# The product for B, C and dt: weights as the loaded operand on four column tiles, then one small product that adds and turns

## The chip, the cores and the metric

One Trainium2 chip, of which the kernel uses one core. The metric is the device time of one launch in microseconds. The kernel before takes 2164.77 us, the median of three runs from 2162.27 to 2166.21.

## The reference

The input is 32 sequences of 128 tokens with 512 channels, and a style vector for each sequence. Two layers follow one another, each with a residual sum.

- The first is attention with 16 heads of 32 channels, with weights that the style scales.
- The second is a selective scan. Its input is projected to 1024 inner channels and 1024 gate channels; the inner half goes through a convolution of four taps, SiLU and a layer norm.

What the change touches stands in these lines of the second layer, with 1024 inner channels and a state of 16:

```python
xc = silu(conv(xr) + b_conv)
mu, var = xc.mean(-1), xc.var(-1)
xn = (xc - mu) / sqrt(var + 1e-5) * ln_g + ln_b
Bm, Cm, dt = split(xn @ W_xproj.T, 3, axis=-1)      # 16 columns each
dt = tanh(dt @ W_dt.T + b_dt) * 0.01
Bd = Bm * minimum(norm(xn), 1.0)
# scan over tokens: h = clip(h * Ad + Bd * xt, -10, 10); yt = Ct . h
```

The result is y times SiLU of the gate, projected back to 512 channels and added to the input. Everything is float32.

## The kernel before, in words

**Staging.** The work of one sequence is spread over several iterations of an outer loop of 44 (`ITERS`). In iteration i the layer norm of sequence i runs (`L_LN`), the attention of sequence i-1 (`L_ATT`), the inner projection, convolution and SiLU of sequence i-2 (`L_INN`), the coefficients B, C and dt of sequence i-3 (`L_COEF`), and from iteration 11 on the scan, which takes 16 tokens of eight sequences at once (`L_SCAN`), with its output from iteration 12 on (`L_OUT`). So the inner part is active in iterations 2 to 33, once for each sequence. Iterations 2 to 10 have it without the scan, 11 to 33 with it, and 34 to 43 are scan and output alone.

**Order.** Each iteration has 16 slots. Every engine has its own program: for each slot it calls the stages in a fixed order, and each stage issues what it has in that slot. Nothing is reordered at run time; a wait holds all that stands behind it on its engine. VectorE takes, in a slot, scan, coefficients, output, gates, layer norm, attention, inner; ScalarE begins each slot with the scaling of a block for the scan (line 448); TensorE goes quad (the scan's readout, line 929), gates, attention, inner, coefficients, output, layer norm; SyncE issues all DMAs.

**PSUM banks.** `BANKS` lists, for each of the six shared banks, who holds it and in which order within an iteration. `begin(name, n)` makes TensorE wait until all earlier holders have been emptied; `filled` and `emptied` give the semaphore and count with which others wait for the holder.

**The place of the change.** In slot 12 TensorE turns the inner activations `xc` (channels on partitions, eight chunks of 128 channels by 128 tokens) to token order, banks `c0` and `c1`. In slot 14 (line 910) it forms `proj`: for each chunk the 128 by 128 activations are the loaded operand and the 128 by 48 weights `w_x` the moving one, eight products summed in bank ps2. The norm's gain, its offset, its mean and `W_dt` have been folded into `w_x` and `w_x0` at the start. VectorE reads `proj` in slot 15 (line 725), after the first half of the normalization (line 721), scales it with the reciprocal standard deviation from GpSimd (lines 371 and 373) and adds `w_x0`. In the next iteration VectorE finishes the normalization (line 731), GpSimd gives the norm (lines 378 and 380), VectorE scales B (line 736), and TensorE turns the three coefficients in slot 6 (line 918, bank ps2), which ScalarE reads (lines 514 and 515).

**Around it on TensorE:** slot 12 the transposes of `xc` (line 826), slot 13 the attention's second product `pv` on column tiles of 32 (line 881) and half of the output projection (line 956), slot 14 `proj` and then the other half (line 956), slot 15 the attention's output projection `w` (line 833) and the transposes of the next input `xnT` (line 826), then slot 0 of the next iteration with the last quad (line 929). Before iteration 12 there is no output projection, so `w` follows directly on `proj`. VectorE's slot 0 has, from iteration 12 on, the state kept over a block border (line 617), a scan step (line 630), line 731 and the second residual (line 690).

**At the start** SyncE issues nine small loads (line 257) ahead of the large weights, and the engines wait for all nine (`MISC`).

Of the kernel before, what the change touches and what calls it, by code (L numbers as in the profile page):

```python
# [5 lines left out]
NB, T, H = 32, 128, 512  # L6
HEADS, DH = 16, 32
CI, DS = 1024, 16
P = 128
HM, CM = H // P, CI // P  # L10
# [9 lines left out]
L_LN, L_ATT, L_INN, L_COEF = 0, 1, 2, 3  # L20
L_DER, L_SCAN, L_OUT = 2 + GB, 3 + GB, 4 + GB
ITERS = NJ + L_OUT
SLOTS = 16
# [6 lines left out]
BANKS = {  # L30
    "pa": [("q", L_ATT), ("xr0", L_INN), ("v", L_ATT), ("g1", L_SCAN), ("out", L_OUT)],
    "pi": [("k", L_ATT), ("xr1", L_INN), ("g0", L_SCAN), ("u", L_ATT), ("w", L_ATT)],
    "ps0": [("s0", L_ATT), ("vT", L_ATT), ("p0", L_ATT), ("pv", L_ATT)],
    "ps1": [("s1", L_ATT), ("p1", L_ATT), ("xnT", L_LN)],
    "ps2": [("x1oT", L_SCAN), ("s2", L_ATT), ("coefT", L_COEF), ("z0", L_OUT), ("p2", L_ATT), ("c0", L_INN), ("proj", L_INN)],
    "ps3": [("x1T", L_INN), ("s3", L_ATT), ("z1", L_OUT), ("p3", L_ATT), ("c1", L_INN)],
}
BANK = {name: bank for bank, held in BANKS.items() for name, _ in held}
# [3 lines left out]
def active(i, lag):  # L42
    return 0 <= i - lag < NB
# [20 lines left out]
def build(nc, a):  # L64
# [4 lines left out]
    ACT = mybir.ActivationFunctionType  # L69
# [4 lines left out]
    def sb(name, shape, dtype=f32):  # L74
        return ctx.enter_context(nc.sbuf_tensor(name, shape, dtype))

    def sem(name):
        return ctx.enter_context(nc.semaphore(name))

    with ctx:  # L80
# [7 lines left out]
        w_out = sb("w_out", [P, CM, H])  # L88
        w_x = sb("w_x", [P, CM, 3 * DS])
        w_x0 = sb("w_x0", [P, 3 * DS])  # L90
        rows = sb("rows", [P, 3, CI])
        ident = sb("ident", [P, P])
        mask = sb("mask", [P, 4, 32])
        cvec = sb("cvec", [P, CM, 7])
        table = sb("table", [P, NB, NF])
        small = sb("small", [DS, 2])
# [17 lines left out]
        xc = sb("xc", [P, CM, T])  # L114
# [14 lines left out]
        proj = sb("proj", [P, 3 * DS])  # L129
# [21 lines left out]
        bank = {name: ctx.enter_context(nc.psum_tensor(name, [P, 512], f32)) for name in BANKS}  # L151

        def flat(ap):
            return ap.rearrange("p m t -> p (m t)")
# [14 lines left out]
        fold = xr[:, 2, 8:40]  # L169
# [19 lines left out]
        full = {name: sem(f"{name}_full") for name in BANKS}  # L189
        free = {name: sem(f"{name}_free") for name in BANKS}  # L190
# [45 lines left out]
        s_tg = sem("tanh_gate_ready")  # L236
        s_z = sem("z_ready")
        s_out = sem("result_stored")
        MISC = 9

        block = ctx.enter_context(nc.Block())

        def filled(name, n):
            return full[BANK[name]], nth[name, n] + 1

        def emptied(name, n):
            return free[BANK[name]], nth[name, n] + 1
# [5 lines left out]
        @block.sync  # L253
        def _(sp):
            for dst, name in ((cond_t, "cond_t"), (cvec[:], "cvec"), (w_x[:], "w_x"), (w_xdt, "w_xdt"), (w_dt, "w_dt"),
                              (small[:], "small"), (fold, "fold"), (ident[:], "ident"), (mask[:], "mask")):
                sp.dma_start(dst, a[name]).then_inc(s_misc, 16)
            sp.dma_start(x_tok[:], a["x"][0]).then_inc(s_x, 16)
            sp.dma_start(s1_res[:], a["cond"][0:1, 0:H].broadcast_to([P, H])).then_inc(s_x, 16)
# [164 lines left out]
        def _(act):  # L424
            act.wait_ge(s_misc, 16 * MISC)
            nc.scalar.activation(cond_sq, cond_t.rearrange("p k b -> p (k b)"), ACT.Square).then_inc(s_sq, 1)
# [23 lines left out]
            def kept(name, n, dst, src):  # L450
                act.wait_ge(*filled(name, n))
                nc.scalar.activation(dst, src, ACT.Copy).then_inc(free[BANK[name]], 1)  # L452
# [27 lines left out]
            def inner(s, m):  # L480
                if s == 3:
                    if m > L_SCAN - L_INN:
                        act.wait_ge(*emptied("g1", m - (L_SCAN - L_INN) - 1))
                    act.wait_ge(s_x1st, 64 * m)
                    kept("x1T", m, x1_tok[:], bank["ps3"][:])
                if s in (4, 8):
                    hh = s // 4 - 1
                    if hh == 0 and m:
                        act.wait_ge(*filled("proj", m - 1))
                    act.wait_ge(*emptied(f"xr{hh}", m))  # L490
                    for c in range(4 * hh, 4 * hh + 4):
                        last = nc.scalar.activation(xc[:, c, :], xr[:, c, 3:3 + T], ACT.Identity,  # L492
                                                    bias=cvec[:, c, 4:5], scale=cvec[:, c, 3:4])
                    last.then_inc(s_c3, 1)
                if s in (8, 11):
                    hh = s // 11
                    act.wait_ge(s_cv, m * 24 + 12 * hh + 12)
                    act.wait_ge(s_sl, m * 2 + hh)
                    nc.scalar.activation(th[:], xc[:, 4 * hh:4 * hh + 4], ACT.Tanh, scale=0.5).then_inc(s_th, 1)
                if s == 13:  # L500
                    if m:
                        act.wait_ge(s_xst, 64 * m)
                    for hh in range(2):
                        kept(f"c{hh}", m, xn_tok[:, H * hh:H * hh + H], bank[BANK[f"c{hh}"]][:])

            def coefficients(s, c):
                if s == 1:
                    act.wait_ge(s_xn2, c + 1)
                    act.wait_ge(*filled("proj", c))
                    nc.scalar.activation(flat(xc[:]), xn_tok[:], ACT.Square, accum_out=norm[:, 0:1]).then_inc(s_ss, 1)  # L510
                if s == 7:
                    act.wait_ge(*filled("coefT", c))
                    act.wait_ge(s_rst, 16 * c)
                    nc.scalar.activation(raw[:, 0:2, :], chunks(bank["ps2"][0:DS, 0:2 * T], 2), ACT.Copy)
                    nc.scalar.activation(dt_t[:], bank["ps2"][0:DS, 2 * T:3 * T], ACT.Tanh, bias=small[:, 0:1]).then_inc(free["ps2"], 1)
# [37 lines left out]
        def _(dve):  # L553
# [19 lines left out]
            nc.vector.memset(ones16[:], 1.0)  # L573
            dve.wait_ge(s_misc, 16 * MISC)
            dve.wait_ge(s_dtw, 1)
# [205 lines left out]
        def _(pe):  # L781
            pe.wait_ge(s_misc, 16 * MISC)
            for k in range(CM):
                last = nc.tensor.matmul(bank["pi"][:, 96 + DS * k:96 + DS * k + DS], w_xdt[:, P * k:P * k + P], w_dt,
                                        start=True, stop=True)
# [26 lines left out]
            for j, src in enumerate((wg_sum, wb_sum)):  # L812
                last = nc.tensor.matmul(bank["pi"][:, 48 * j:48 * j + 48], ones, src, start=True, stop=True)
# [6 lines left out]
            def begin(name, n):  # L820
                pe.wait_ge(free[BANK[name]], nth[name, n])
# [66 lines left out]
            def layer_norm(s, n):  # L888
                if s == 15:
                    pe.wait_ge(s_xn, n + 1)  # L890
                    transposes("xnT", n, lambda j: x_tok[:, P * j:P * j + P])

            def inner(s, m):
                if s == 2:
                    pe.wait_ge(*emptied("w", m))
                    transposes("x1T", m, lambda j: x1_t[:, j, :])
                if s == 3:
                    if m == 0:
                        pe.wait_ge(s_win, 16)
                    by_channel("xr0", m, w_in, 0, x1_t)  # L900
                if s == 5:
                    by_channel("xr1", m, w_in, H, x1_t)
                if s == 12:
                    for hh in range(2):
                        pe.wait_ge(s_sl, m * 2 + hh + 1)
                        transposes(f"c{hh}", m, lambda j: xc[:, 4 * hh + j, :])
                if s == 14:
                    begin("proj", m)
                    for k in range(CM):
                        last = nc.tensor.matmul(bank[BANK["proj"]][:, 0:48], xc[:, k, :], w_x[:, k, :], start=(k == 0), stop=(k == CM - 1))  # L910
                    last.then_inc(full[BANK["proj"]], 1)

            def coefficients(s, c):
                if s == 6:
# [45 lines left out]
            for i in range(ITERS):  # L960
                for s in range(SLOTS):
                    if s == 0 and active(i, L_OUT):
                        quad(i - L_OUT, QUADS - 1)
                    if s in (4, 8, 12) and active(i, L_SCAN):
                        quad(i - L_SCAN, s // 4 - 1)
                    if active(i, L_SCAN):
                        gates(s, i - L_SCAN)
                    if active(i, L_ATT):
                        attention(s, i - L_ATT)
                    if active(i, L_INN):  # L970
                        inner(s, i - L_INN)
                    if active(i, L_COEF):
                        coefficients(s, i - L_COEF)
                    if active(i, L_OUT):
                        output(s, i - L_OUT)
                    if active(i, L_LN):
                        layer_norm(s, i - L_LN)

# [48 lines left out]
```

## Time and profile before

| | |
|---|---|
| median of three runs | 2164.77 us (2162.27 to 2166.21) |
| the profiled execution | 2170.38 us, its span 2168.6 us |
| TensorE busy | 1907.0 us, 88% of the span, mean granted clock 0.954 of full |
| VectorE busy | 1686.0 us, 78% |
| ScalarE busy | 1159.3 us, 53% |
| GpSimd busy | 558.9 us, 26% |
| DMA | 63.7% of 16 engines on the main queue, 171 GB/s |

The profile is of one execution. A busy share says how long an engine had something in it, not that it set the time; the chain that ended last, followed backwards from the last instruction, says that.
### The profile page before, as it was taken

What the parts mean: (1) busy time and instruction counts of PE and PEld (TensorE: products, weight loads), DVE (VectorE), ACT (ScalarE), POOL (GpSimd) and SP (SyncE); (2) the same over time, 40 slices, a digit from 0 to 9 for tenths busy, and PEclk for the clock granted to TensorE, in tenths of its full rate; (3) what the DMA queues carried; (4) which work ended last, traced back from release to release, by engine and by line L of the source; (5) the groups of instructions that cost most, each with busy time, mean ns of one, the idle gap of its engine ahead of it and who ended that gap; (6) DMA issues with size and microseconds to landing.
All of it is one profiled execution on the core that took longest, in us unless ns stands there. A gap on an engine that the chain in (4) does not pass through costs nothing.

```text
span 2168.6 us, 36662 instructions
## 1 busy us (share of the span) xinstructions
PE 1907.0 (88%) x13764; PEld 1314.1 (61%) x13764; DVE 1686.0 (78%) x2843; ACT 1159.3 (53%) x2416; POOL 558.9 (26%) x486
## 2 busy tenths in 40 slices
PE   5888888898999999999999999999999976776767
PEld 4877778776676666666667666666666642222222
DVE  3556565689888888889988888888888887777774
ACT  4234333465555566666666655556665655545543
POOL 1122212223322322232233333323223222122121
PEclk9999899999999999999999999999999998888887
DMA  6011011167777676777766677767767779999995
GB/s 277 21 55 35 31 31 57 33 169 194 195 195 193 182 188 180 190 198 196 193 187 191 186 195 195 192 188 187 188 179 187 196 193 243 238 229 245 235 228 130
DMA packets 128016, 369.97 MB, mean 171 GB/s; under 512 B 27216, under 2 KB 28240, under 8 KB 126944
## 3 DMA queue, kind: packets, MB, share of 16 engines
q1 hardware_dynamic: 127840, 367.63, 63.7%
q8 instruction: 110, 1.80, 0.4%
q14 instruction: 66, 0.54, 0.1%
HBM read 333.23 MB, written 34.34 MB: 169 GB/s over the span
## 4 chain that ended last, share of the span: by engine, by line
PE 54%; issue 19%; DVE 14%; ACT 8%; POOL 3%; DMA 2%; SPq 1%; POOLq 0%; ACTq 0%; DVEq 0%
PE pi L833 17%; PE pa L833 10%; PE pa L956 8%; DVE ring L630 5%; PE ps L826 5%; PE pa L840 5%; DVE xc L705 4%; PE py L929 4%; PE ps L910 3%; ACT xc L492 2%; ACT prob L473 2%; PE ps L858 2%; PE ps L881 1%; DVE x_t L674 1%; POOL zb L397 1%
## 5 line engine op out<-in xcount | busy, mean ns | idle before, releaser
L630 DVE CUSTOM_DVE_ANT_0 ring<-ring,xb,top 128x1024 f32<-128x1024 f32 x512 | 734.2, 1434 | 60.1 <-ACT xb L448 49.2
L448 ACT ACTIVATE xb<-xb,bq 128x1024 f32<-128x1024 f32 x512 | 586.9, 1147 | 334.3 <-DMA xb<-xn_d 306.2
L929 PE MATMUL py<-ring,c_bd 128*32 128x512 f32 x2048 | 277.4, 664 | 126.5 <-DVE ring L630 126.5
L364 POOL TENSOR_TENSOR prob<-prob,rinv 128x512 f32<-128x512 f32 x128 | 134.1, 1051 | 601.1 <-DVE rinv L667 601.1
L705 DVE SCALAR_TENSOR_TENSOR xc<-xr,cvec,xc 128x128 f32<-128x128 f32 x768 | 261.6, 407 | 0.6 <-ACT xc L492 0.5
L833 PEld LDWEIGHTS pi<-xn_t,w 128*128 128x128 f32 x2048 | 245.7, 199 | 14.5 <-issue 10.0
L833 PE MATMUL pi<-xn_t,w 128*128 128x128 f32 x2048 | 248.7, 282 | 3.3 <-DVE x_t L690 3.3
L956 PE MATMUL pa<-w_out,z_t 128*128 128x512 f32 x512 | 241.2, 618 | 0.0
L929 PEld LDWEIGHTS py<-ring,c_bd 128*32 128x32 f32 x2048 | 57.5, 116 | 269.8 <-issue 176.3
L473 ACT ACTIVATE prob<-ps,nmax 128x128 f32<-128x128 f32 x512 | 177.3, 356 | 5.9 <-DVE nmax L662 5.9
L956 PEld LDWEIGHTS pa<-w_out,z_t 128*128 128x128 f32 x512 | 96.6, 198 | 119.4 <-issue 119.4
L492 ACT ACTIVATE xc<-xr,cvec 128x128 f32<-128x128 f32 x256 | 105.1, 482 | 76.1 <-DVE xr L698 76.1
L371 POOL TENSOR_SCALAR rstd<-mv 128x1 f32<-128x1 f32 x32 | 40.0, 1251 | 373.4 <-DVE mv L718 373.4
L833 PE MATMUL pa<-xn_t,w 128*128 128x128 f32 x1024 | 122.9, 279 | 9.7 <-ACT xn_t L452 9.7
L452 ACT ACTIVATE xn_t<-ps 128x512 f32<-128x512 f32 x32 | 19.1, 596 | 207.9 <-PE ps L826 207.9
L833 PEld LDWEIGHTS pi<-q_t,w 128*128 128x128 f32 x1024 | 120.0, 194 | 11.1 <-issue 10.0
L833 PEld LDWEIGHTS pa<-xn_t,w 128*128 128x128 f32 x1024 | 119.0, 195 | 12.3 <-ACT xn_t L452 12.3
L404 POOL TENSOR_TENSOR zb<-zb,gate 128x512 f32<-128x512 f32 x64 | 108.0, 1695 | 68.0 <-DVE zb L755 68.0
L840 PE MATMUL pi<-w_in,x1o_t 128*128 128x512 f32 x256 | 122.7, 624 | 1.9 <-DVE xr L698 1.9
L833 PE MATMUL pi<-x_t,w_in 128*128 128x128 f32 x1024 | 122.8, 278 | 0.0
L833 PE MATMUL pi<-q_t,w 128*128 128x128 f32 x1024 | 121.7, 278 | 0.8 <-DVE q_t L653 0.8
L350 POOL TENSOR_TENSOR x_tok<-x_tok,s_res 128x512 f32<-128x512 f32 x32 | 51.6, 1613 | 270.2 <-DMA s_res<-in_cond 270.2
(128 smaller groups left out, 2900.5 us busy)
## 6 DMA issues: line engine op xcount, KB each, us to landing
xb<-xn_d SPq DMA_DIRECT2D x512, 512.0 KB, 5.6
xn_d<-xn_tok SPq DMA_DIRECT2D x128, 128.0 KB
zb<-xn_d SPq DMA_DIRECT2D x32, 512.0 KB, 5.3
x_tok<-in_x SPq DMA_DIRECT2D x32, 256.0 KB, 2.6
s_res<-in_cond SPq DMA_DIRECT2D x32, 256.0 KB, 4.4
s_res<-in_x_t SPq DMA_DIRECT2D x32, 256.0 KB, 8.2
x_d<-thg SPq DMA_DIRECT2D x128, 64.0 KB
x_o<-x_d SPq DMA_DIRECT2D x32, 256.0 KB, 4.8
```

Source lines behind the costliest of these rows:

```text
L364: nc.gpsimd.tensor_tensor(prob[:, j], prob[:, j], rinv[:, 4 * j:4 * j + 4, None].to_broadcast([P, 4, T]), ALU.mult).then_inc(s_pr, 1)
L404: nc.gpsimd.tensor_tensor(zb[:, r], zb[:, r], gate[:, r], ALU.mult).then_inc(s_z, 1)
L448: nc.scalar.activation(xb[buf][:], xb[buf][:], ACT.Copy, scale=bq[e % 2][:, s:s + 1]).then_inc(s_u, 1)
L473: last = nc.scalar.activation(prob[:, j, m, :], chunks(bank[f"ps{j}"][:])[:, m, :], ACT.Exp, bias=nmax[:, col:col + 1], accum_out=rsum[:, ...
L492: last = nc.scalar.activation(xc[:, c, :], xr[:, c, 3:3 + T], ACT.Identity, bias=cvec[:, c, 4:5], scale=cvec[:, c, 3:4])
L630: nc.vector._custom_dve(bass.dve_ops.TENSOR_ADD_SAT, out=ring[:, entry(j, s), :], in0=ring[:, entry(j, s - 1), :], in1=xb[step % XBUF][:], ...
L705: nc.vector.scalar_tensor_tensor(out=xc[:, c, :], in0=xr[:, c, k:k + T], scalar=cvec[:, c, k:k + 1], in1=xc[:, c, :], op0=ALU.mult, op1=AL ...
L826: last = nc.tensor.transpose(bank[BANK[name]][:, P * j:P * j + P], src(j), ident[:])
L833: last = nc.tensor.matmul(bank[BANK[name]][:, P * m:P * m + P], weights[:, k, col + P * m:col + P * m + P], src[:, k, :], start=(k == 0), ...
L840: last = nc.tensor.matmul(bank[BANK[name]][:], src[:, k, :], weights[:, k, col:col + H], start=(k == 0), stop=(k == HM - 1))
L929: last = nc.tensor.matmul(py[32 * col:32 * col + 32, H * half:H * half + H], c_bd[j % 2][:, s, :], ring[:, entry(j, s), H * half:H * half ...
L956: last = nc.tensor.matmul(bank["pa"][:], z_t[:, k, :], w_out[:, k, :], start=(k == 0), stop=(k == CM - 1))
```

## The change

The eight products with the activations loaded become sixteen with the weights loaded: 128 by 32 weights, four column tiles of the array, the activations as the moving operand of 128 columns. Column tiles 0 and 1 take `w_x` columns 0 to 31, tiles 2 and 3 columns 16 to 47; tiles 0 and 2 sum chunks 0 to 3, tiles 1 and 3 chunks 4 to 7. The result `pp` (128 by 128, the transposed halves) is copied to SBUF (`proj_p`) by ScalarE in slot 14. One product with `proj_p` loaded and a constant 128 by 48 matrix `unite` moving adds the halves and brings them back to token order. It stands in a new slot 16: after all else of slot 15 on TensorE, so behind `w` and `xnT`. `pp` takes the place of `proj` in bank ps2, `proj` moves to the end of ps0, and a tenth small load brings `unite`.

```diff
-    "ps0": [("s0", L_ATT), ("vT", L_ATT), ("p0", L_ATT), ("pv", L_ATT)],
+    "ps0": [("s0", L_ATT), ("vT", L_ATT), ("p0", L_ATT), ("pv", L_ATT), ("proj", L_INN)],
-    "ps2": [... ("c0", L_INN), ("proj", L_INN)],
+    "ps2": [... ("c0", L_INN), ("pp", L_INN)],
+        unite = sb("unite", [P, 3 * DS])
+        proj_p = sb("proj_p", [P, T])
-        MISC = 9
+        MISC = 10
# SyncE, small loads
-                              (small[:], "small"), (fold, "fold"), (ident[:], "ident"), (mask[:], "mask")):
+                              (small[:], "small"), (fold, "fold"), (unite[:], "unite"), (ident[:], "ident"), (mask[:], "mask")):
# ScalarE, inner: before the next xc is written (s == 4)
-                        act.wait_ge(*filled("proj", m - 1))
+                        act.wait_ge(*filled("pp", m - 1))
# ScalarE, inner, new
+                if s == 14:
+                    if m:
+                        act.wait_ge(*filled("proj", m - 1))
+                    act.wait_ge(*filled("pp", m))
+                    nc.scalar.activation(proj_p[:], bank[BANK["pp"]][:, 0:T], ACT.Copy).then_inc(free[BANK["pp"]], 1)
# ScalarE, coefficients (s == 1)
-                    act.wait_ge(*filled("proj", c))
+                    act.wait_ge(*filled("pp", c))
# TensorE, inner
                 if s == 14:
+                    begin("pp", m)
+                    for k in range(4):
+                        for col in range(4):
+                            c = DS * (col // 2)
+                            last = nc.tensor.matmul(bank[BANK["pp"]][32 * col:32 * col + 32, 0:T], w_x[:, 4 * (col % 2) + k, c:c + 32],
+                                                    xc[:, 4 * (col % 2) + k, :], start=(k == 0), stop=(k == 3))
+                    last.then_inc(full[BANK["pp"]], 1)
+                if s == 16:
+                    pe.wait_ge(*emptied("pp", m))
                     begin("proj", m)
-                    for k in range(CM):
-                        last = nc.tensor.matmul(bank[BANK["proj"]][:, 0:48], xc[:, k, :], w_x[:, k, :], start=(k == 0), stop=(k == CM - 1))
-                    last.then_inc(full[BANK["proj"]], 1)
+                    nc.tensor.matmul(bank[BANK["proj"]][:, 0:48], proj_p[:], unite[:], start=True, stop=True).then_inc(full[BANK["proj"]], 1)
# TensorE, end of each iteration, after all slots
+                if active(i, L_INN):
+                    inner(SLOTS, i - L_INN)
# host
+        "unite": np.concatenate([np.eye(32, 48)] * 2 + [np.eye(32, 48, DS)[:, :] * (np.arange(32)[:, None] >= DS)] * 2).astype(np.float32),
```

## Rows read from the trace of the kernel before

**Rows 1.** The page: the span, and the chain that ended last, by engine.
```profile
span 2168.6 us, 36662 instructions
PE 54%; issue 19%; DVE 14%; ACT 8%; POOL 3%; DMA 2%; SPq 1%; POOLq 0%; ACTq 0%; DVEq 0%
```

**Rows 2.** The chain in order of time, iterations with scan: start us, us, what.
```profile
1021.09 1.06 PE ps L826 x8
...
1079.56 1.06 PE ps L826 x8
1080.62 1.01 PE ps L881 x32
1081.63 3.63 PE pa L956 x8
1085.26 1.72 PE ps L910 x16
1086.98 3.50 PE pa L956 x8
1090.48 3.57 PE pi L833 x32
1094.05 0.44 PE ps L826 x4
```

**Rows 3.** Groups of instructions, line 910: busy us, mean ns, then idle before.
```profile
L910 PE MATMUL ps<-w_x,xc 128*128 128x48 f32 x512 | 61.2, 273 | 0.0
```

**Rows 4.** The chain in order of time, an iteration without scan.
```profile
146.09 1.92 PE ps L910 x16
148.01 3.64 PE pi L833 x32
```

**Rows 5.** Timeline from 1090 to 1105 us: start us, us, engine, line, [idle before].
```profile
1090.52 0.69 DVE L758 SCALAR_TENSOR_TENSOR x_o<-pa,x_o 128x512 f32<-128x512 f32 x1 [3.39 <-PE pa L956]
1092.32 0.26 DVE L725 SCALAR_TENSOR_TENSOR proj<-ps,rstd,w_x 128x48 f32<-128x48 f32 x1
...
1094.59 0.60 ACT L452 ACTIVATE xn_t<-ps 128x512 f32<-128x512 f32 x1 [7.48 <-PE ps L826]
...
1099.38 2.31 POOL L350 TENSOR_TENSOR x_tok<-x_tok,s_res 128x512 f32<-128x512 f32 x1 [8.25 <-DMA s_res<-in_cond]
...
1100.54 0.69 DVE L653 TENSOR_TENSOR q_t<-pa,table 128x512 f32<-128x512 f32 x1
1101.15 1.62 DVE L630 CUSTOM_DVE_ANT_0 ring<-ring,xb,top 128x1024 f32<-128x1024 f32 x1
...
1103.47 1.27 POOL L404 TENSOR_TENSOR zb<-zb,gate 128x512 f32<-128x512 f32 x1
1103.54 1.24 DVE L736 TENSOR_SCALAR proj<-proj,norm 128x16 f32<-128x16 f32 x1 [0.77 <-POOL norm L380]
...
1104.35 3.74 PE L833 MATMUL pa<-x_t,w_in 128*128 128x128 f32 x32
```

**Rows 6.** Line 736 over the whole span: duration ns min/median/max.
```profile
L736 DVE TENSOR_SCALAR proj<-proj,norm x32: 221/1232/1246, 114.3 to 1794.3; 128x16 f32<-128x16 f32 x32
```

**Rows 7.** Waits from 580 to 1690 us: total, times, longest us.
```profile
ACT raw L514 <- PE ps L918: 22.5, 19, 1.5
```

**Rows 8.** Timeline of ScalarE at 1528 us.
```profile
1527.91 0.37 ACT L514 ACTIVATE raw<-ps 16x256 f32<-16x256 f32 x1 [0.58 <-PE ps L918]
```

**Rows 9.** Timeline of iteration 11, the first with scan.
```profile
504.02 0.60 PE L826 MATMUL ps<-ident,x_tok 128*128 128x128 f32 x4
...
505.77 0.27 DVE L725 SCALAR_TENSOR_TENSOR proj<-ps,rstd,w_x 128x48 f32<-128x48 f32 x1 [0.44 <-POOL rstd L373]
```

**Rows 10.** Timeline of iteration 32.
```profile
1735.52 0.26 DVE L725 SCALAR_TENSOR_TENSOR proj<-ps,rstd,w_x 128x48 f32<-128x48 f32 x1
```

**Rows 11.** The chain in iteration 32.
```profile
1730.17 3.52 PE pa L956 x8
```

**Rows 12.** The DMA issues of SyncE at the start.
```profile
4.44 0.43 SPq L257 DMA_DIRECT2D mask<-in_mask  x1
```

More of the change, by code:

```diff
@@ L32 @@
     "pi": [("k", L_ATT), ("xr1", L_INN), ("g0", L_SCAN), ("u", L_ATT), ("w", L_ATT)],
-    "ps0": [("s0", L_ATT), ("vT", L_ATT), ("p0", L_ATT), ("pv", L_ATT)],
+    "ps0": [("s0", L_ATT), ("vT", L_ATT), ("p0", L_ATT), ("pv", L_ATT), ("proj", L_INN)],
     "ps1": [("s1", L_ATT), ("p1", L_ATT), ("xnT", L_LN)],
-    "ps2": [("x1oT", L_SCAN), ("s2", L_ATT), ("coefT", L_COEF), ("z0", L_OUT), ("p2", L_ATT), ("c0", L_INN), ("proj", L_INN)],
+    "ps2": [("x1oT", L_SCAN), ("s2", L_ATT), ("coefT", L_COEF), ("z0", L_OUT), ("p2", L_ATT), ("c0", L_INN), ("pp", L_INN)],
     "ps3": [("x1T", L_INN), ("s3", L_ATT), ("z1", L_OUT), ("p3", L_ATT), ("c1", L_INN)],
@@ L238, in build @@
         s_out = sem("result_stored")
-        MISC = 9
+        s_pp = sem("proj_parts_kept")
+        MISC = 10
         block = ctx.enter_context(nc.Block())
```

## The prediction

> **What bounds the kernel now.** I read the page first: the span, and the chain that ended last, where TensorE holds 54% [rows 1]. A share over the whole span mixes stages, so the chain in order of time comes next. With the scan running it repeats every 58.47 us: the transposes of `xc` start at 1021.09 and again at 1079.56 [rows 2]. From there it stays on TensorE, piece against piece, through `pv`, half of the output projection, line 910, the other half, `w` and `xnT` [rows 2], and it leaves TensorE only at the transposes of the coefficients in the next iteration's slot 6, for which ScalarE waits at line 514 [rows 7]. So in these iterations what TensorE saves in slot 14 shortens the loop, until ScalarE or VectorE would be late at line 514. Without the scan (iterations 2 to 10) line 910 lies in the chain as well, directly ahead of `w` [rows 4].
>
> How late can the others be? ScalarE waited at line 514 22.5 us over 19 iterations, 1.18 on average [rows 7]. It gets there after VectorE has fed it, so a delay of VectorE in the iteration's first half has about that much room; the smallest wait is 0.58 [rows 8]. That room decides this prediction.
>
> **The product itself.** Line 910 takes 1.72 us between the two halves of the output projection [rows 2]: 16 records, so 0.1075 us each, at 48 columns moved; 512 records are 32 times this [rows 3]. The new `pp` has 16 products of 128 by 32 weights and 128 moved columns on four column tiles. Line 881 has exactly this shape and count (32 records) and takes 1.01 us in the chain [rows 2]. What a change between whole array and column tiles costs is read from the same rows: the half projection after line 881 takes 3.63 us, the one after line 910 3.50, so leaving costs 0.13.
>
> - Iterations 12 to 31: before 1.72 + 3.50 = 5.22, after 1.01 + 3.63 = 4.64, a saving of 0.58 us.
> - The small product behind `xnT`: two records at 0.1075, 0.22 us, in the open since the quad follows. Net 0.36 us for each of 20 iterations.
> - Iterations 2 to 10: before 1.92 + 3.64 = 5.56 [rows 4], which has the change of mode ahead of line 910 (0.20 over the 1.72). After, `pp` follows `pv` in the same mode and pays no entry: `w`, 16 products of 128 moved columns on the whole array, takes 3.57 us [rows 2], and four tiles side by side a quarter of it, 0.89 (line 881's 1.01 is this and 0.12 of entry). Then `w` at 3.64 + 0.13. That is 4.66, a saving of 0.90 us. The small product falls into TensorE's wait for ScalarE's copy of `xnT` (that copy alone is 0.60 [rows 5]) and costs nothing. Nine iterations give 8.1 us.
>
> The bounds of `pp`: not under that 0.89; and 3.57 if the tiles took turns, which would cost 32 x 2 us, but line 881, with other operands in every tile, shows that they do not. I take its 1.01.
>
> The Trainium skill, "TensorEngine Tiling (Array Packing)", section Tiling Modes, says that changing the tiling mode drains the engine, which speaks against putting a tiled product between two untiled ones. Behind the row above, the drain is the 0.13 us on leaving and the like on entering; both stand in the sum, and the page has no price of its own.
>
> **ScalarE's copy** of 128 by 128 costs between 0.37 us (line 514's 16 by 256 [rows 8]) and 0.60 (128 by 512 [rows 5]); I take 0.4. ScalarE now waits in slot 14 for `pp`, and behind it stand two scalings of blocks for the next scan steps. It then has nothing until `xnT`, for which it sits idle 7.48 us [rows 5]; the wait and the copy fit in that, and the scan steps in question come after it. I count zero; without this cover ScalarE's work behind it would start up to 5.65 us later (1.01 + 3.63 + 1.01, from the end of the transposes to the end of `pp`). The small product waits for the copy, which is done during the 3.50 us of the half projection.
>
> **The move of the small product** is the real risk. VectorE's line 725 needs `proj`. Before, it ran at 1092.32, 1.80 us after line 758 began at 1090.52 [rows 5], which is released by the output projection. Afterwards the output projection ends at 1090.48 - 0.58 = 1089.90; `w` (3.57), `xnT` (0.44) and the small product (0.22) end at 1094.13, and with the 0.04 that lay between the projection's end and line 758, line 725 starts at 1094.17. VectorE is held for 1.85 us, and behind line 725 stand line 617, a scan step, lines 731, 690, the next scan steps and `q`.
>
> What gives way: line 736 sat idle 0.77 us for GpSimd's norm, and then took 1.24 us beside a GpSimd operation of 1.27 that began 0.07 earlier [rows 5], while alone it takes 0.22 [rows 6]. So of 1.85 us, 0.77 is absorbed for sure if GpSimd's norm is on time (its line 350 waits for a DMA started by `xnT`, which comes earlier now), and up to another 1.0 if line 736 escapes the collision. VectorE is behind by 0.1 to 1.1 us at line 736, by collisions moved elsewhere up to 1.4; I take the middle, 0.8. Line 514 becomes late by this, less its own wait, and the loop changes by the larger of that and -0.36. With waits spread from 0.58 to the mean of 1.18 and above, most iterations keep the full 0.36 at a delay of 0.8, a few lose up to 0.2: I take 20 x -0.27 = -5.4 us. At 0.2 of delay it is -7.2, at 1.4 it is 20 x (1.4 - 1.18) = +4.4.
>
> The Trainium skill, "SBUF — State Buffer", on the shared port pair, says that VectorE and GpSimd take it exclusively and the loser is blocked for the whole instruction. Behind line 736's two durations, the trace agrees. By the rule a delayed VectorE can also meet line 350, and lose; that is the third rival.
>
> **Single places.** Iteration 11: line 725 starts at 505.77 after a wait for GpSimd, and `xnT` began at 504.02 [rows 9], so the product is there in time; but the chain is GpSimd's, gain 0. Iteration 32 has no `xnT`: the output projection ends at 1733.69 - 0.58 = 1733.11 [rows 11], `w` and the small product at 1736.90, against line 725 at 1735.52 [rows 10]; VectorE's chain goes through it: +1.4. Iteration 33 has no `w` either: -0.6. At the start the tenth load adds an issue of 0.43 us [rows 12] in front of the large weights: +0.5. `x1oT` no longer waits for line 725, nothing gained there but in iteration 33.
>
> **Sum:** -8.1 - 5.4 + 1.4 - 0.6 + 0.5 = -12.2 us. The profiled execution took 2170.38 (its span 2168.6 of rows 1, 1.8 around it) and lies 5.6 above the median of 2164.77. I carry the difference over: 2152.6 us.
>
> **The rivals.**
>
> - The late `proj` takes the place of what TensorE saved: VectorE is 1.4 us behind in every iteration with scan, nothing absorbed at line 736's collision. -8.1 + 4.4 + 1.3 = -2.4: 2162 us. For it: VectorE has hardly a gap there, and GpSimd must run its operations somewhere. Against: the waits of rows 7.
> - The change does less than it says: `pp` costs what line 910 did, 1.72, because each tile's weights and moved columns come from other places. The tiled product then saves nothing, the extra steps stay: 20 x (0.13 + 0.22) + 1.3 = +8, and about 0 in iterations 2 to 10: 2173. Against it: line 881 in rows 2 has other operands for every tile too.
> - Slower, by one mechanism: VectorE's scan step of slot 1, shifted by 1.85, starts at the moment GpSimd takes line 350 (1.27 us at least, 2.31 in rows 5 where GpSimd was the loser), loses, and is behind by 1.85 - 0.77 + 1.27 = 2.35, with the other collision still there. `q` then leaves bank pa at 1100.54 + 0.69 + 1.85 + 1.27 = 1104.35, and TensorE, which wants it at 1104.35 - 0.36 = 1104.0 [rows 5], waits too. The loop changes by 2.35 - 1.18 = +1.17: -8.1 + 23.4 + 1.3 = +16.6, 2181 us. It makes the kernel slower from a delay of 1.52 us at line 514 on (20 x 0.34 outweighs the 6.8 gained elsewhere). Against it: line 350 waits for its DMA, which now comes earlier than the shifted step, and GpSimd lost in rows 5.
>
> **How the numbers follow.** Forecast 0.57, the first rival 0.20, `pp` at its old price 0.07, slower 0.10, the remaining 0.06 a gain beyond 16 us or other. About 0.2%, 4.3 us, is what a measurement of this kernel can tell from no change. Faster by more holds the forecast, the small rest and a part of the first rival: 0.68. Within 0.2%: 0.18. Slower: 0.14. The range goes down to -8.1 - 7.2 - 0.6 and 1.9 more for collisions that fall away, 2147, and up to 2166, which takes in the first rival.
>
> **What would show it.** `pp` at 1.0 us in the chain, the half projection behind it at 3.63; the product on TensorE behind `xnT` at 0.22. Line 725 with a new wait of about 2.4 us for TensorE after line 721 (1.85, and the 0.58 by which line 758 is earlier). The period of 58.47 at 58.1 to 58.2; without scan, line 910's and `w`'s 5.56 us at 4.66. Line 514's waits shorter, near 0.3. The forecast is wrong if line 514 no longer waits for TensorE, if line 690 or 653 releases TensorE, or if ScalarE's scalings hold up scan steps in slots 15 and 0.

## The result and the profile after

The changed kernel takes 2144.14 us (median of four runs, 2142.95 to 2146.30) against 2165.49 for the kernel before (2162.27 to 2171.11). The ratio is 0.9895, with a 95% interval of 0.9877 to 0.9912: 1.0% faster. The forecast was 12.2 us less, 2152.6 us; the measurement is 21.4 us less, and it lies 2.9 us below 2147, the low end of the range. The direction was right, and so was the mechanism on TensorE; the size was not. Most of the miss lies in the last stretch, to which the forecast gave nothing but 0.6 us.

The page of the kernel after: the span, busy times of the engines, the chain by engine, and what the main DMA queue did (packets, MB, share of 16 engines).

```profile
span 2141.2 us, 37910 instructions
PE 1879.6 (88%) x14340; PEld 1284.2 (60%) x14340; DVE 1673.1 (78%) x2843; ACT 1165.8 (54%) x2448; POOL 566.6 (26%) x486
PE 54%; issue 18%; DVE 14%; ACT 8%; POOL 3%; DMA 2%; SPq 0%; POOLq 0%; DVEq 0%; ACTq 0%
q1 hardware_dynamic: 127984, 367.66, 62.8%
```

TensorE still has 54% of the chain, as in [rows 1]. The chain in order of time, in an iteration with scan (start us, us, what), answers to [rows 2]:

```profile
1005.31 1.06 PE ps L834 x8
...
1063.37 1.06 PE ps L834 x8
1064.43 1.01 PE ps L889 x32
1065.44 3.63 PE pa L972 x8
1069.07 1.01 PE ps L921 x32
1070.08 3.63 PE pa L972 x8
1073.71 3.57 PE pi L841 x32
1077.29 0.44 PE ps L834 x4
1077.72 0.16 PE ps L927 x2
```

`pp` is line 921, the small product line 927. `pp` takes 1.01 us and the half projection behind it 3.63, both as the sum had them; the small product takes 0.16 and not 0.22. The period is 58.06 us here (1005.31 to 1063.37) where it was 58.47.

The same view without scan, which answers to [rows 4]: 0.87 + 3.78 = 4.65 us where it was 5.56.

```profile
101.05 0.87 PE ps L921 x32
101.92 3.78 PE pi L841 x32
```

The timeline of VectorE and ScalarE behind it answers to [rows 5], and the last two rows, line 744 over the whole span (min/median/max ns) and the waits from 570 to 1670 us, to [rows 6] and [rows 7]:

```profile
1070.21 0.28 ACT L512 ACTIVATE proj_p<-ps 128x128 f32<-128x128 f32 x1 [4.00 <-PE ps L921]
...
1073.75 0.69 DVE L766 SCALAR_TENSOR_TENSOR x_o<-pa,x_o 128x512 f32<-128x512 f32 x1 [2.81 <-PE pa L972]
...
1078.00 0.27 DVE L733 SCALAR_TENSOR_TENSOR proj<-ps,rstd,w_x 128x48 f32<-128x48 f32 x1 [1.97 <-PE ps L927]
...
1088.48 0.22 DVE L744 TENSOR_SCALAR proj<-proj,norm 128x16 f32<-128x16 f32 x1
```
```profile
L744 DVE TENSOR_SCALAR proj<-proj,norm x32: 220/223/1243, 112.2 to 1774.5; 128x16 f32<-128x16 f32 x32
```
```profile
ACT raw L522 <- PE ps L934: 12.9, 18, 0.9
```

VectorE now waits 1.97 us for the small product before line 733 (725 before), and ScalarE's copy costs 0.28 us inside its idle time. Line 744 (736 before) no longer waits for GpSimd in these iterations, and mostly no longer runs beside it: its median is 0.223 us where it was 1.232. ScalarE's wait at line 522 (514 before) is 0.72 us on average, and was 1.18.

**Where the time went.** Three profiles of either kernel give the stretches between the first records of line 910 (921 after), in iterations 2, 11, 12, 32 and 33. The means in us:

| stretch | before | after | change | forecast |
|---|---|---|---|---|
| start to iteration 2 | 103.5 | 103.3 | -0.2 | +0.5 |
| iteration 2 to 11 | 396.0 | 386.4 | -9.6 | -8.1 |
| iteration 11 to 12 | 59.6 | 60.2 | +0.5 | 0 |
| iteration 12 to 32 | 1169.5 | 1162.0 | -7.5 | -5.4 |
| iteration 32 to 33 | 49.6 | 50.5 | +0.9 | +1.4 |
| iteration 33 to the end | 388.4 | 381.9 | -6.4 | -0.6 |
| sum | 2166.5 | 2144.2 | -22.3 | -12.2 |

The sums are the means of three spans each. The surplus over the forecast, 10.1 us, is in three places: 1.5 us without scan, 2.1 with scan, and 5.8 in the last stretch, where the forecast took off 0.6 us for iteration 33 and nothing else; the other stretches add 0.7. All terms but the last stretch together miss by 4.3 us, which would have left the time inside the range.

### The profile page after: what moved, and what is told of

Read it like the earlier page. It is cut to its first block, busy times and chain, and to the rows that moved or that the text cites. A ratio compares the mean times of both kernels' runs of the same rounds, so it can differ in the third digit from the quotient of the medians.

```text
span 2141.2 us, 37910 instructions
## 1 busy us (share of the span) xinstructions
PE 1879.6 (88%) x14340; PEld 1284.2 (60%) x14340; DVE 1673.1 (78%) x2843; ACT 1165.8 (54%) x2448; POOL 566.6 (26%) x486
## 3 DMA queue, kind: packets, MB, share of 16 engines
q8 instruction: 115, 1.88, 0.4%
## 4 chain that ended last, share of the span: by engine, by line
PE 54%; issue 18%; DVE 14%; ACT 8%; POOL 3%; DMA 2%; SPq 0%; POOLq 0%; DVEq 0%; ACTq 0%
PE pi L841 18%; PE pa L841 10%; PE pa L972 8%; DVE ring L638 5%; PE pa L848 5%; PE ps L834 5%; DVE xc L713 4%; PE py L945 4%; ACT xc L495 2%; ACT prob L476 2%; PE ps L866 2%; PE ps L889 2%; DVE x_t L682 1%; PE ps L921 1%; POOL zb L400 1%
## 5 line engine op out<-in xcount | busy, mean ns | idle before, releaser
L407 POOL TENSOR_TENSOR zb<-zb,gate 128x512 f32<-128x512 f32 x64 | 123.7, 1940 | 76.6 <-DVE zb L763 76.6
L841 PE MATMUL pa<-x_t,w_in 128*128 128x128 f32 x1024 | 119.7, 275 | 0.0
L841 PEld LDWEIGHTS pi<-x_t,w_in 128*128 128x128 f32 x1024 | 116.7, 192 | 4.6 <-issue 0.8
```

Source lines behind the costliest of these rows:

```text
L407: nc.gpsimd.tensor_tensor(zb[:, r], zb[:, r], gate[:, r], ALU.mult).then_inc(s_z, 1)
L841: last = nc.tensor.matmul(bank[BANK[name]][:, P * m:P * m + P], weights[:, k, col + P * m:col + P * m + P], src[:, k, :], start=(k == 0), ...
```

## The experiments

In the expectations under "The last stretch", the stretch behind the last line 910 is given about 11.2 us too short, in every kernel alike, because it was counted from a time base that starts earlier than the span; the differences are not touched by this.

**The clock in the iterations without scan.** TensorE waits there for ScalarE's `v_tok`. These rows of before, in time order on TensorE, have the wait of 4.61 us and what follows it: `u` (32 records of line 833) takes 5.17 us, where a group of the same size takes 3.74 in the same view in [rows 5].

```profile
133.72 1.12 PE L826 MATMUL ps<-ident,v_tok 128*128 128x128 f32 x4 [4.61 <-ACT v_tok L452]
134.63 1.91 PE L826 MATMUL ps<-ident,prob 128*128 128x128 f32 x8
136.34 5.17 PE L833 MATMUL pi<-xn_t,w 128*128 128x128 f32 x32
```

The granted clock falls from 2.4 to 1.2 GHz around the end of such a wait, between 2.1 us before it and 0.7 us after it in six profiles, and rises again 3.4 or 6.8 us later. From iteration 2 to 11 either kernel has eight waits of 4.6 us. In the kernel before five of them have the longer stretch at 1.2 GHz, 44.4 us in all, in each of three profiles; in the changed one two or three have it, 34.1, 37.5 and 37.5 us. Two kernels fill the wait.

```diff
+                if s == 7 and early(n + L_ATT):        # TensorE, attention
+                    for _ in range(16):
+                        nc.tensor.matmul(py[:, 0:P], ident[:], ident[:], start=True, stop=True)
```

In the kernel before:

> The kernel before, with 16 dummy products of 128 by 128 (into py, which nobody reads before iteration 11) in slot 7 of iterations 1 to 10, where TensorE waits about 4.6 us for ScalarE's v_tok. Theory C (clock): the part of the surplus in iterations 2 to 10 came from TensorE's granted clock: 44.4 us at half clock between the first line 910 and that of iteration 11 before, 34.1 us after, and an iteration with 3.4 us more of it is 1.2 to 1.4 us longer. Then filling the gap keeps the clock up, the nine steps shrink from 396.3 - 50.7 - ... to 41.0 or so each, and the kernel gets 9 to 18 us faster: 2148 to 2156. Rival D: the surplus is work that the change takes off the chain and that the sum missed; then the filler does nothing to the steps (42.4 to 43.8 stay) or makes them longer, 2163 to 2175.

In the changed kernel:

> The changed kernel with the same 16 dummy products. Theory C: with the clock up in both, the step of an iteration without scan differs from that of e1 by what the product saves alone, 0.9 us (0.8 to 1.0), 8 us over nine, and not by the 10.6 us measured without filler; time 2144 - 14 = about 2130 to 2137. Rival D: the difference between the two stays 10.6 us or more over these nine steps, and the time stays at 2144 or above.

Measured: 2148.68 us (2146.76 to 2152.01), ratio 0.9928 (0.991 to 0.9946), and 2132.72 us (2126.53 to 2137.55), ratio 0.9851 (0.9824 to 0.9878). The wait is now 1.05 us in the first of them, and no stretch at 1.2 GHz is left in iterations 2 to 11 in either:

```profile
132.53 3.74 PE L866 MATMUL py<-ident 128*128 128x128 f32 x32
137.31 0.66 PE L826 MATMUL ps<-ident,v_tok 128*128 128x128 f32 x4 [1.05 <-ACT v_tok L452]
137.81 1.04 PE L826 MATMUL ps<-ident,prob 128*128 128x128 f32 x8
```

The transposes of `prob` behind the wait take 1.04 us where they took 1.91.

The view of busy times by stretch has PEclk, the granted share, behind the engines. Before, and before with the dummy products:

```profile
103.00:450.00 347.00, 291.03 (x2566) 264.06 (x2566) 202.74 (x490) 126.60 (x432) 70.23 (x88) 0.94 0.15 45
```
```profile
103.00:450.00 347.00, 318.42 (x2967) 290.31 (x2968) 214.90 (x506) 134.16 (x444) 76.21 (x94) 1.00 0.17 50
```

Iterations 2 to 11 take 380.4 us (from 396.0) and 372.3 (from 386.4). The first eight of the nine steps from one iteration to the next are 41.3 us each, and 40.4 in the changed kernel, without the alternation between 42.4 and 43.8 (the ninth, into iteration 11, is 50.2 and 49.3). With the clock up in both, the two kernels differ by 8.2 us over this stretch, 0.91 for each of nine iterations: that is the forecast's 0.90. The other 1.5 us of the 9.6 go away with the half-clock time, so they came from the clock. Theory C holds. Why the changed kernel meets the longer stretch less often was not tested. 160 products that nobody reads, 16 in each of ten iterations, are worth 11 to 17 us here.

**Does the late `proj` cost anything?** The small product goes ahead of `w` from iteration 12 on.

```diff
+                    if s == 15 and active(i, L_INN) and i >= L_OUT:    # ahead of attention(s, ...)
+                        inner(SLOTS, i - L_INN)
...
-                if active(i, L_INN):
+                if active(i, L_INN) and i < L_OUT:
                     inner(SLOTS, i - L_INN)
```

> The changed kernel with the small product moved ahead of w from iteration 12 on (before that it stays where the change has it). Theory A (the late proj is absorbed): line 733 no longer waits for TensorE 2.0 us, but line 744 collides with GpSimd again and takes 1.24 us in place of 0.22; the period with scan stays at 58.05 within 0.05, iteration 32 gets back about 1.1 us; time 2142 to 2144. Rival B (the late proj eats part of the gain): the period falls to 57.9 or less, over 3 us in all, time 2140 or less.

Measured: 2142.48 us (2139.53 to 2144.15), ratio 0.99 (0.9881 to 0.9919). The stretch from 12 to 32 takes 1162.3 us against 1162.0; iteration 32 gets back 0.5 us, half of what was expected. Line 744 runs beside GpSimd again, ScalarE's wait at line 522 is 1.4 us on average, and `w`, now right behind the small product, takes 3.64 us instead of 3.57 (timeline group, waits from 570 to 1670 us, chain):

```profile
L744 DVE TENSOR_SCALAR proj<-proj,norm x32: 221/1234/1246, 111.4 to 1774.0; 128x16 f32<-128x16 f32 x32
```
```profile
ACT raw L522 <- PE ps L934: 26.7, 19, 1.8
```
```profile
1073.33 0.15 PE ps L927 x2
1073.48 3.64 PE pi L841 x32
```

Without the hold VectorE gets to line 744 some 1.7 us sooner, and then takes 1 us longer there. So the hold does not vanish at line 744: about 0.7 us of it reach ScalarE, whose wait at line 522 is 0.7 us in the changed kernel and 1.4 here. TensorE still comes last there in both, so the loop does not feel it. The period is 58.12 here, longer by the 0.07 us of `w`. Taking the hold away gains nothing: theory A, with ScalarE's wait as a second thing that absorbs.

**How far may it move?** The small product goes behind the last quad as well.

```diff
-                if active(i, L_INN):
-                    inner(SLOTS, i - L_INN)
+                    if s == 0 and active(i, L_COEF):     # behind quad(i - L_OUT, QUADS - 1)
+                        inner(SLOTS, i - L_COEF)
```

> The changed kernel with the small product one step later still: behind the last quad of slot 0 (1.85 us). Theory A (the late proj is absorbed only because line 744 escapes GpSimd, and about 0.7 us is left, the wait of line 522): VectorE is held 1.85 us more, 0.7 of it is absorbed, the period with scan goes from 58.05 to 59.2 (58.9 to 59.4), 20 to 25 us in all, time 2163 to 2170. Rival B (VectorE has ample room there): the period stays at 58.05 to 58.15, time 2144 to 2146.

Measured: 2205.57 us (2195.80 to 2206.94), ratio 1.0173 (1.015 to 1.0196), slower than both kernels. The period is 60.8 us. The loss of a period is over twice what theory A gave (59.2), and its limit was the wrong one. Timeline of this kernel:

```profile
1107.68 0.27 DVE L733 SCALAR_TENSOR_TENSOR proj<-ps,rstd,w_x 128x48 f32<-128x48 f32 x1 [4.02 <-PE ps L927]
...
1109.15 2.03 POOL L353 TENSOR_TENSOR x_tok<-x_tok,s_res 128x512 f32<-128x512 f32 x1 [6.56 <-DMA s_res<-in_cond]
1109.97 2.29 DVE L739 SCALAR_TENSOR_TENSOR xn_tok<-xn_tok,rstd,rows 128x1024 f32<-128x1024 f32 x1
...
1112.19 1.11 DVE L698 SCALAR_TENSOR_TENSOR x_t<-pi,table,x_t 128x128 f32<-128x128 f32 x4
1113.36 1.83 PE L841 MATMUL pi<-xn_t,w 128*128 128x128 f32 x14 [1.76 <-DVE x_t L698]
```

TensorE waits for line 698, the second residual, which empties bank pi for `k`. In the changed kernel line 698 ended 1.1 us before `k` began. VectorE is held 2.05 us more, and then line 739 takes 2.29 us beside GpSimd's line 353, where it took 1.28 in the changed kernel. Together this is 3.1 us at line 698, more than the room, and TensorE is held at a place where nothing absorbs it. So the third rival's collision, with line 350 (now 353), happens here, with line 739 in the place of a scan step. The prediction named line 690 (now 698) among what would make it wrong; it had not measured the room.

**The mode of the array.** `pp` moves to slot 13, right behind the tiled `pv`.

```diff
-                if s == 14:
+                if s == 13:          # TensorE, inner: pp ahead of the first half of the output projection
                     begin("pp", m)
```

> The changed kernel with pp in slot 13, right behind the other tiled product, ahead of the first half of the output projection instead of between its halves. Theory M (the change of array mode is paid each way): pp takes 0.87 us instead of 1.01 and the second half 3.50 instead of 3.63, so the period falls by 0.27 to 57.78, 5.5 us over 20 iterations, time 2138.5. Rival: the 0.13 us are no cost of the mode but of the first weight load of each group; then the period stays at 58.05 and the time at 2144.

Measured: 2137.49 us (2134.25 to 2138.74), ratio 0.9872 (0.9855 to 0.989). Its chain:

```profile
1062.67 1.01 PE ps L889 x32
1063.69 0.87 PE ps L921 x32
1064.56 7.06 PE pa L972 x16
```

0.87 + 7.06 = 7.93 us where the changed kernel needs 3.63 + 1.01 + 3.63 = 8.27. The period is 57.72. Of the 0.34 us, 0.14 is the entry into the tiled mode and 0.13 to 0.20 the way out, so theory M holds and the rival, which left the period at 58.05, does not. The Trainium skill, "TensorEngine Tiling (Array Packing)", section Tiling Modes, has the rule that a change of mode drains the engine. The trace agrees that a change costs time, some 0.3 us for a pair; that it is a drain, the rows don't show.

**The four tiles.** The same turned product on the whole array, 8 products, the small one with a 48 by 48 identity.

```diff
+                    for k in range(CM):
+                        last = nc.tensor.matmul(bank[BANK["pp"]][0:48, 0:T], w_x[:, k, :], xc[:, k, :],
+                                                start=(k == 0), stop=(k == CM - 1))
```

> The changed kernel with pp as 8 products on the whole array: 128 by 48 weights loaded, 128 columns moved, sums over all 8 chunks, so the small product only turns (48 by 48 identity). Theory T (the gain is the four tiles side by side): pp takes 16 records at 0.11 us, 1.75 us, the small product 0.16 on top, period 58.47 + 0.2 = 58.65, iterations without scan as before or 0.1 longer; time 2163 to 2170. Rival: the smaller weight loads (48 columns in place of 128) save by themselves; then pp takes 1.2 us or less and the time is under 2155.

Measured: 2184.94 us (2182.79 to 2186.99), ratio 1.0087 (1.0072 to 1.0103). The untiled product gains nothing, as theory T says, but the loss against the kernel before (19 us) is several times what it gave. The period is 59.11 us, against 58.65 expected.

```profile
1092.93 3.63 PE pa L970 x8
1096.56 1.88 PE ps L919 x16
1098.43 3.63 PE pa L970 x8
```

The group with 48 weight columns and the one behind it pay what a tiled group pays (1.88 and 3.63, not 1.75 and 3.50), and the small product on 48 rows takes 0.35 us in place of 0.16; these three make up 0.45 of the 0.46 us over the expected period. That 48 columns or rows mean a change of mode is inferred from these durations. Half-clock time grows to 47.8 us. Smaller weight loads save nothing when 128 columns are moved instead of 48; the same load with 48 columns moved was not run. The gain comes from the four tiles working at once.

**The last stretch.** Each kernel was profiled twice more, unchanged.

> The kernel before, profiled a second time, unchanged. If the half-clock time of iterations 2 to 10 belongs to the kernel and not to one execution, it is again 44 us (41 to 48) and the nine steps again sum to 396 us; if it is luck of one execution it falls anywhere from 30 to 50. The stretch after the last inner part, 379.6 us in the first profile, should come nearer to the 372 of all other kernels.

> The changed kernel, profiled a second time, unchanged. If it belongs to the kernel, the half-clock time of iterations 2 to 10 is again 34 us (31 to 38) and their sum 385.7 us; the period with scan is 58.05 again.

> The kernel before, a third profile. The stretch from the last line 910 to the end took 379.6 and 375.8 us; its instructions are the same in all kernels here, and the others took 366 to 377. If it is noise of the loads for the scan, it falls anywhere in 366 to 380, the nine steps sum to 396 us again; if the kernel before is slower there by itself, it takes 375 to 380 again.

> The changed kernel, a third profile. The same stretch took 371.7 and 371.8 us; noise: anywhere in 366 to 380; a property of the kernel: 371 to 372 again. The nine steps sum to 385.5 to 387.

Measured, one time each: 2165.83, 2149.24, 2168.77 and 2145.78 us. The half-clock time comes back as given above, 44.4 us before and 37.5 after, and the nine steps sum to 395.9 and 395.7 before, 386.8 and 386.6 after. The stretch from the last line 910 to the end is 390.9, 386.8 and 387.4 us before, 382.8, 383.1 and 379.9 after. The difference repeats, in instructions that are the same but for iteration 33, though each kernel scatters by 3 to 4 us, and the third profile after lies 2 us under what a fixed property would give. The first and third row are this stretch, before and after; the second is its middle before, with the DMA engines 99% busy (behind PEclk the DMA share and GB/s):

```profile
1777.70:2168.60 390.90, 271.61 (x1040) 97.47 (x1038) 267.80 (x255) 188.34 (x194) 85.95 (x43) 0.84 0.90 218
```
```profile
1830.00:2140.00 310.00, 215.10 (x828) 74.83 (x828) 223.88 (x211) 160.42 (x163) 66.37 (x30) 0.83 0.99 236
```
```profile
1758.40:2141.20 382.80, 266.26 (x1058) 96.01 (x1057) 268.48 (x256) 189.63 (x196) 87.09 (x43) 0.85 0.89 223
```

The engines do about the same work and wait for the loads of the scan. That the loads come at 223 GB/s in place of 218 is the same bytes over a shorter time, so it names no cause. Of the change two things reach this far by themselves: two new buffers shift all later ones in SBUF, and there is one input more. A third possibility is the state in which the engines and queues leave the inner part.

```diff
+        unite = sb("unite", [P, 3 * DS])      # in the kernel before; one kernel with the tenth load, one without
+        proj_p = sb("proj_p", [P, T])         # a third: unite alone, behind all other buffers, with the load
```

> The kernel before with the two new buffers and the tenth small load of the change, and nothing else of it. Theory P (placement): the last stretch falls from 377 to about 371 us and the time from 2165.5 to 2160 or less (plus about 0.5 for the load). Theory N (noise of the profiles, or an effect of how TensorE and VectorE leave the inner part): it stays at 373 to 380 and the time at 2163 to 2168.

> The kernel before with the two new buffers allocated at the place where the change has them, unused. Theory P by SBUF addresses: last stretch near 371, time about 2159. Theory P by the extra input in DRAM, or N: 373 to 380, time 2163 to 2168.

> The kernel before with the tenth input and its load, into a buffer allocated behind all others. Theory P by the extra input in DRAM: last stretch near 371, time about 2160. Theory P by SBUF addresses, or N: 373 to 380, time 2163 to 2168.

| kernel | median us (range) | ratio (95%) | last stretch |
|---|---|---|---|
| buffers and load | 2164.88 (2161.39 to 2170.17) | 0.9991 (0.9979 to 1.0003) | 386.3 |
| buffers only | 2162.10 (2160.86 to 2167.59) | 0.9983 (0.9973 to 0.9993) | 383.4 |
| load only | 2165.25 (2163.28 to 2173.47) | 0.9997 (0.9986 to 1.0007) | 394.7 |

The shifted buffers alone make the kernel 0.17% faster, 3.7 us, with an interval that excludes no change; with the load the interval includes it. The input alone does nothing that can be measured. No run meets theory P's numbers, 382 us in this stretch and 2159 or 2160 in all; the buffers alone come nearest. So the place of the buffers may explain a part of the 5.8 us: 2 to 4 us by these two ratios, anything from nothing to all of it by their intervals. The cause is not settled. One profile of a kernel says little here: over all kernels of this study the stretch took 383.9 to 394.7 us in the five profiles with unshifted buffers (the 383.9 is the kernel before with the dummy products), and 376.7 to 387.6 in the twelve with shifted ones. The means differ by 6.4 us, but ten of these twelve also have the changed product. Why a shift by 704 bytes for each partition should matter to the loads was not tried.

**What can be added.** `pp` in slot 13, the dummy products, and with or without the small product ahead of `w`.

> The changed kernel with pp in slot 13, the small product ahead of w from iteration 12 on, and the 16 dummy products in iterations 1 to 10. If the three add up: -7 for slot 13, -2 for the place of the small product, -11 for the clock, from 2144 to 2124 to 2127. If the small product's place takes back what slot 13 gives (it then waits for ScalarE's copy less, VectorE collides at line 744): 2129 or more.

> As the run before, with the small product where the change has it (behind xnT). From 2144, -7 for slot 13, -11 for the clock: 2126. The period with scan is 57.72 as in the run with slot 13 alone; the steps without scan are 40.4 in each iteration.

Measured: 2124.19 us (2121.55 to 2127.88), ratio 0.9808 (0.9792 to 0.9824), and 2126.71 us (2126.03 to 2133.15), ratio 0.9825 (0.9807 to 0.9843). Both lie where the parts add up. The 2.5 us between them are less than the range of either, so they do not show that the small product's place is worth something. Here is the chain of the first, the lowest median of this study:

```profile
1056.10 0.87 PE ps L924 x32
1056.97 7.07 PE pa L975 x16
1064.04 0.15 PE ps L930 x2
1064.19 3.64 PE pi L841 x32
```

## Why the prediction was off

The step that failed is the term for the last stretch. The sum put it at -0.6 us, iteration 33 alone, and so put the rest at nothing without a reason; it measured -6.4. The other mis-sized terms are smaller: the clock without scan, no term at all, was worth 1.5 us, and the loop with scan gave 7.5 us where 5.4 stood in the sum. What the change does on TensorE was described rightly, and what absorbs VectorE's hold was among the cases described, but priced too low.

- **`pp` at 1.01 us, the way out at 0.13, without scan 0.90 us for each iteration:** right. Measured 1.01, 0.13 and 0.91.
- **The small product:** forecast 0.22, measured 0.16; over 20 iterations that is 1.2 us.
- **ScalarE's copy** (0.4, hidden) took 0.28 us and was hidden.
- **The hold of VectorE:** the wait at line 733 was forecast as 2.4 us; it is 1.97, since line 729 ahead of it took 0.4 longer beside GpSimd. The hold itself was right: line 733 starts 8.93 us behind the start of `pp` (1078.00 - 1069.07), line 725 started 7.06 behind that of line 910 (1092.32 - 1085.26), 1.87 us later where 1.85 was forecast. What was mis-sized is what is left of it downstream. The forecast gave 0.8 us, the middle between 0.1 and 1.4, and charged 20 x 0.09 for it. In fact VectorE does not wait for the norm and escapes the collision at line 744 (0.22 for 1.24 us): it leaves line 744 19.63 us behind the start of `pp`, and left line 736 19.52 behind that of line 910. That is the 0.1 us of the prediction's low end, counted against the kernel before. The 0.7 us found above counts against the kernel without the hold, whose VectorE is released by the output projection some 0.6 us earlier than in the kernel before. Each typical period keeps its full 0.36 and has the 0.06 above: 58.05. That is 3.0 us more than forecast over 20 iterations, the small product's 1.2 among them; a few longer periods (the mean of all is 58.10) take 0.9 back, which leaves the 2.1 of the table. The prediction's own case of a delay of 0.2 us gave 7.2 here, and 7.5 was measured. The 0.8 was a middle of bounds; the rows gave no reason for it.
- **Iteration 32** (+1.4 forecast) cost 0.9 us from 32 to 33; the small product ahead of `w` gave back 0.5 of it, so the late `proj` is at least a part of the cause.
- **The clock** was not a term. The table shown before has only its mean, 0.954, and the prediction asked no row for it. The iterations without scan met 1.2 GHz for 7 to 10 us less, worth 1.5 us.
- **The last stretch** was priced at -0.6 and gave -6.4: the largest miss. The prediction took it for granted that a stretch whose instructions do not change keeps its time. It changed by 6.4 us, where the profiles of one kernel differ by 3 to 4. The cause is open: the place of the buffers may account for 2 to 4 us of it.
- **The range:** its low end, 2147, allowed only for the program's own terms at their bounds and 1.9 us more. It held nothing for the DMA-bound stretch or the clock, though the three runs shown already spread over 4 us.
- **The rivals:** that the late `proj` eats the gain, and that line 350 wins against a scan step, both fell for this change with the small product ahead of `w`: taking the wait away gains nothing. `pp` at its old price fell with its row. What the slower rival described is real one step further on, behind the quad: VectorE loses 1.0 us to line 350 (now 353) there, but at line 739, and TensorE is held through line 698 and bank pi, not through `q` and bank pa.

## What to carry to other kernels

A wait that is put into an engine's path can be free if what it delays had waits or collisions of its own behind it: look at the idle time and at the longest and shortest duration of each small instruction behind the wait, and subtract what the delay removes. Then look for collisions that the delay creates. List every buffer that the held engine empties and how long before its use, since the nearest of these sets how far the wait may grow. Put tiled products beside each other, and where a dense engine waits some 4.6 us for another, ask the granted clock of the rows behind the wait. Profile both kernels more than once before a stretch that waits for loads is taken as unchanged.

## What was not expected of the hardware

- Products of the four column tiles ran at a quarter of the untiled time also with accumulation over four steps: 16 products of 128 columns in 0.87 us, against 3.57 for as many on the whole array.
- Eight products with 48 weight columns loaded and 128 moved took 1.88 us and lengthened the group behind them to 3.63, as a tiled group does; with 128 loaded and 48 moved it was 1.72 and 3.50.
- A wait of 4.6 us on TensorE comes with 3.4 or 6.8 us at 1.2 GHz that begin around its end, and filling 3.7 us of it with products that nobody reads took this from 44.4 us to none over nine iterations.
- A stretch of some 385 us that waits for loads took 6.4 us less with the same instructions, over three profiles of each kernel; the cause is open.
